# Slot table by rows and a transpose, scatters and weight copies in small parts, row fetches further ahead

**Profiler page.** How to read it: one execution, slowest core, us unless ns; L and a number is a source line. 1 busy time by engine, 2 the same in 40 slices (tenths; PEclk the granted TensorE clock), 3 DMA queues, 4 the chain that set the end, 5 groups by cost and what they waited for, 6 DMA issues and landing times.

```text
span 2402.0 us, 31207 instructions; the slowest of 8 cores (2341.4 to 2402.0 us)
## 1 busy us (share of the span) xinstructions
PE 1793.2 (75%) x9706; PEld 791.3 (33%) x9886; DVE 1071.8 (45%) x1961; ACT 872.5 (36%) x1050; POOL 432.5 (18%) x491
## 2 busy tenths in 40 slices
PE   0589878879959999881498877756557576777899
PEld 0244345544313233220132233323223233333344
DVE  4563356654449878860377622222212222223221
ACT  1125434431348888870488722111112121222100
POOL 1000134431000000027100012111121112111342
PEclk9999989999979999995699988888878788888999
DMA  8112522252466666670423434343563535432586
GB/s 183 51 30 38 93 62 87 84 117 67 111 133 103 101 76 105 105 96 1 9 36 36 172 105 133 142 123 124 149 149 110 149 132 157 133 97 67 154 262 188
DMA packets 114572, 256.40 MB, mean 107 GB/s; under 512 B 42976, under 2 KB 59872, under 8 KB 109424
## 3 DMA queue, kind: packets, MB, share of 16 engines
q0 software_dynamic: 67168, 150.80, 32.2%
q1 hardware_dynamic: 47248, 103.60, 13.0%
HBM read 278.57 MB, written 79.39 MB: 149 GB/s over the span
## 4 chain that ended last, share of the span: by engine, by line
PE 48%; DMA 18%; issue 9%; ACT 9%; DVE 8%; another core or an unknown queue 4%; POOL 2%; SPq 1%; DVEq 0%; ACTq 0%; POOLq 0%
DMA arena<-xn_d,arena 14%; ACT arena L1185 8%; PE ps L956 6%; PE ps L858 5%; PE ps L993 5%; PE ps L942 4%; PE ps L607 4%; PE ps L924 4%; PE ps L847 3%; PE ps L914 3%; DMA arena<-x 3%; PE ps L833 3%; PE ps L584 2%; PE ps L759 2%
## 5 line engine op out<-in xcount | busy, mean ns | idle before, releaser
L1185 ACT ACTIVATE arena<-ps 128x1024 bf16<-128x1024 f32 x512 | 510.9, 1026 | 213.5 <-PE ps L847 106.2
L1557 DVE TENSOR_TENSOR arena<-arena 128x1024 bf16<-128x1024 bf16 x512 | 347.8, 687 | 173.1 <-ACT arena L1185 114.8
L858 PE MATMUL ps<-arena 128*65 128x512 bf16 x1024 | 322.1, 397 | 75.4 <-DVE arena L1528 44.1
L847 PE MATMUL ps<-arena 64*128 64x512 bf16 x1024 | 202.4, 392 | 92.3 <-issue 49.0
L1607 DVE CAST arena<-ps 128x1024 bf16<-128x1024 f32 x94 | 115.1, 1224 | 329.3 <-PE ps L942 329.3
L956 PE MATMUL ps<-arena 128*128 128x512 bf16 x987 | 254.8, 410 | 7.8 <-DVE arena L1589 2.9
L914 PE MATMUL ps<-c_idb,arena 128*128 128x128 bf16 x752 | 71.7, 252 | 250.2 <-DMA arena<-xn_d,arena 249.4
L1070 ACT COPY arena<-ps 128x1024 bf16<-128x1024 bf16 x94 | 95.1, 1012 | 271.6 <-PE ps L914 268.9
L924 PE MATMUL ps<-arena 128*128 128x512 bf16 x748 | 187.1, 394 | 7.5 <-ACT arena L1070 7.0
L463 POOL DMA_INDIRECT arena<-wexp_d,arena x47 | 47.8, 1017 | 726.6 <-PE ps L942 618.6
L956 PEld LDWEIGHTS ps<-arena 128*128 128x128 bf16 x1024 | 108.1, 106 | 154.6 <-issue 56.6
(11 more groups left out here) (183 smaller groups left out, 2135.5 us busy)
## 6 DMA issues: line engine op xcount, KB each, us to landing
wexp_d<-wexp POOLq DMA_DIRECT2D x16, 1536.0 KB
rows_d<-arena SPq DMA_DIRECT2D x94, 256.0 KB, 2.0
arena<-x SPq DMA_DIRECT2D x32, 512.0 KB, 4.4
arena<-erel_d SPq DMA_DIRECT2D x16, 992.0 KB, 8.1
x_d<-arena SPq DMA_DIRECT2D x16, 512.0 KB, 3.6
arena<-x_d SPq DMA_DIRECT2D x16, 512.0 KB, 19.0
yp_d<-arena SPq DMA_DIRECT2D x16, 512.0 KB, 5.0
arena<-yp_d SPq DMA_DIRECT2D x16, 512.0 KB
```

The lines of the kernel that those rows point to most:

```text
L847: k = e.matmul(bank(2 * (s % 2) + h2), kb_[hp % 2][r, kc * 128:(kc + 1) * 128], qb_[hp % 2][r, qb * 512:(qb + 1) * 512], start=True, stop= ...
L858: k = e.matmul(bank(4 + h2)[0:65], v1[:, kc, hd * VW:hd * VW + 65], attn[s % 4][:, h2 * 512:(h2 + 1) * 512], start=(kc == 0), stop=(kc == 15))
L1185: e.activation(attn[s % 4], ps[:, (s % 2) * 1024:(s % 2) * 1024 + 1024], AF.Exp).then_inc(a_ex, 1)
L1557: e.tensor_tensor(av_, av_, est[hp % 2][:, :, f0:f0 + 512], ALU.mult).then_inc(d_bm, 1)
```

**Starting point.**

- median of 3 runs: 2404.73 us (2396.2 to 2405.97)
- profiled execution, its own time: 2403.51 us
- its span (slowest core), and the fastest core's: 2402.0 us, 2341.4 us
- PE busy: 1793.2 us (75%)
- VectorE, ScalarE, GpSimd busy: 1071.8, 872.5, 432.5 us
- mean granted TensorE clock, slowest core: 0.901
- DMA: 256.40 MB, mean 107 GB/s
- chain that ended last: PE, DMA: 48%, 18%
- of it the row fetches from xn_d: 14%

**Task.**

```python
scores = jnp.einsum('bhid,bhjd->bhij', q, k) / jnp.sqrt(jnp.float32(dk))
attn = jax.nn.softmax(scores + bias[None], axis=-1)
out = jnp.einsum('bhij,bhjd->bhid', attn, v)
...
shared_out = jax.nn.silu(sg) * su @ shared_down_w.T
topk_idx, w, _scores = _route(xf, router_w, correction_bias)
combine = jnp.zeros((S, E), xf.dtype).at[jnp.arange(S)[:, None], topk_idx].add(w)
g = jnp.einsum('sc,ech->esh', xf, gate_w)
u = jnp.einsum('sc,ech->esh', xf, up_w)
h = jax.nn.silu(g) * u
hw = h * combine.T[:, :, None]
routed = jnp.einsum('esh,ehc->sc', hw, down_w)
return (shared_out + routed).reshape(B, T, C)
```

**Modification.** The slot table and the token numbers become floats. The table is read back as 94 rows of 128, transposed on TensorE at step 500 of attention and cast to integers by VectorE at step 502. The 16 weight copies become 48 of a third each, one every 7 steps over six pairs of heads; the 64 scatters go out four at a time, 16 times, three steps behind a copy, in the fifth and sixth of these pairs; the last pair's projection weights no longer wait for `d_idx`. Row buffers go from 3 to 6, and `xgather` runs two half blocks further ahead. The first value product of a query block is issued one step later, together with the second.

```diff
@@ sync_prog
-        e.dma_start(out=xidx[:, 0:NTL], in_=slot_d.ap().rearrange("(n p) o -> p (n o)", p=128),
-                    allow_slow_non_contiguous=True).then_inc(sl_z, 16)
+        e.dma_start(out=tabr, in_=slot_d.ap().rearrange("(n p) o -> n (p o)", p=128)).then_inc(sl_z, 16)
@@ gpsimd_prog
-        def copy_w(x, s):
+        def copy_w(i, s):
             e.wait_ge(a_ex, s)
-            e.dma_start(out=wexpd_r[x], in_=wexp_r[x]).then_inc(wc_cp, 16)
+            e.dma_start(out=wexpd_r[i // 3][:, i % 3, :], in_=wexp_r[i // 3][:, i % 3, :]).then_inc(wc_cp, 16)
+
+        def scatter(t, s):
+            e.wait_ge(a_ex, s)
+            if t == 0:
+                e.wait_ge(sl_z, 16)
+                e.wait_ge(d_slot, 1)
+            for k in range(4):
+                e.indirect_dma_start(out=slot_d.ap(), out_offset=bass.IndirectOffsetOnAxis(ap=slot_k[:, k * 16 + t:k * 16 + t + 1], axis=0),
+                                     in_=tokid[:, t:t + 1], in_offset=None).then_inc(sl_st, 16)
...
-            if hp == NP - 1:
-                e.wait_ge(d_idx, 1)
             e.dma_start(out=wkp[hp % 2], in_=wk1_r[hp]).then_inc(wk_ld[hp % 2], 16)
             e.dma_start(out=wqp[hp % 2], in_=wq1_r[hp]).then_inc(wq_ld[hp % 2], 16)
-            if hp < 6:
-                for i in range(3):
-                    copy_w(3 * (hp - 1) + i, 64 * (hp - 1) + 8 + 18 * i)
-            elif hp == 6:
-                copy_w(15, 64 * 5 + 8)
-                e.wait_ge(sl_z, 16)
-                e.wait_ge(d_slot, 1)
-                for t in range(NT):
-                    for k in range(4):
-                        e.indirect_dma_start(out=slot_d.ap(), out_offset=bass.IndirectOffsetOnAxis(ap=slot_k[:, k * 16 + t:k * 16 + t + 1], axis=0),
-                                             in_=tokid[:, t:t + 1], in_offset=None).then_inc(sl_st, 16)
+            if hp == NP - 1:
+                break
+            for i in range(8):
+                copy_w(8 * (hp - 1) + i, 64 * (hp - 1) + 8 + 7 * i)
+                if hp >= 5:
+                    scatter(8 * (hp - 5) + i, 64 * (hp - 1) + 11 + 7 * i)
...
         def xgather(n):
-            if n >= 3:
-                e.wait_ge(p_tx, n - 2)
-            e.indirect_dma_start(out=xg[n % 3], out_offset=None, in_=xn_d.ap(),
-                                 in_offset=bass.IndirectOffsetOnAxis(ap=xidx[:, n:n + 1], axis=0)).then_inc(xg_ld[n % 3], 16)
+            if n >= 6:
+                e.wait_ge(p_tx, n - 5)
+            e.indirect_dma_start(out=xg[n % 6], out_offset=None, in_=xn_d.ap(),
+                                 in_offset=bass.IndirectOffsetOnAxis(ap=xidx[:, n:n + 1], axis=0)).then_inc(xg_ld[n % 6], 16)
...
-        wgather(0)
         xgather(0)
         xgather(1)
+        wgather(0)
+        xgather(2)
+        xgather(3)
         wgather(1)
         for n in range(2, NTL):
-            xgather(n)
+            if n + 2 < NTL:
+                xgather(n + 2)
             if n % 2 and n // 2 + 1 < NW:
                 wgather(n // 2 + 1)
@@ pe_l1
-            if s >= 2:
+            first = s >= 16 and (s - 2) % 16 == 0 and s < 512
+            if s >= 16 and (s - 2) % 16 == 1 and s < 513:
+                av(s - 3)
+            if s >= 2 and not first:
                 av(s - 2)
...
+            if s == XSTEP:
+                e.wait_ge(sl_z, 32)
+                e.wait_ge(d_kq, 64)
+                e.transpose(bank(6)[:, 0:NTL], tabr, ident_f32[0:NTL, 0:NTL]).then_inc(p_rk, 1)
@@ dve_l1
+            if s == XSTEP + 2:
+                assert routed
+                e.wait_ge(p_rk, 2)
+                e.tensor_copy(xidx, bank(6)[:, 0:NTL]).then_inc(d_xi, 1)
```

More of the change, by code:

```diff
@@ L68, in prep_weights @@
     w["ctab"] = tab
-    w["ctok"] = np.ascontiguousarray((np.arange(16)[None, :] * 128 + np.arange(128)[:, None]).astype(np.int32))
-    w["zslot"] = np.zeros((NTL, 128), dtype=np.int32)
+    w["ctok"] = np.ascontiguousarray((np.arange(16)[None, :] * 128 + np.arange(128)[:, None]).astype(np.float32))
+    w["zslot"] = np.zeros((NTL, 128), dtype=np.float32)
     w["sgwT"] = np.ascontiguousarray(g("L1_ffn_shared_gate_w").T)
@@ L94, in build_program @@
     din("router_wT", (C, 16)); din("corr_bias", (16,))
-    din("wexp", (E * 128 * 3, 2048)); din("ctab", (128, 144)); din("ctok", (128, 16), mybir.dt.int32)
-    din("zslot", (NTL, 128), mybir.dt.int32)
+    din("wexp", (E * 128 * 3, 2048)); din("ctab", (128, 144)); din("ctok", (128, 16))
+    din("zslot", (NTL, 128))
     din("sgwT", (C, HS)); din("suwT", (C, HS)); din("sdwT", (HS, C))
@@ L105, in build_program @@
     rows_d = nc.dram_tensor("rows_d", [NTL * 128, C], BF16, kind="Internal")
-    slot_d = nc.dram_tensor("slot_d", [NTL * 128, 1], mybir.dt.int32, kind="Internal")
+    slot_d = nc.dram_tensor("slot_d", [NTL * 128, 1], F32, kind="Internal")
     yp_d = nc.dram_tensor("yp_d", [T, C], F32, kind="Internal")
@@ L167, in build_program @@
     ctab = small(144); n_i = ctab[:, 0:48]; k_i = ctab[:, 80:96]; p_far = ctab[:, 128:129]
-    tokid = small(16).bitcast(I32); slot_k = small(64).bitcast(I32); w_k = small(64)
+    tokid = small(16); slot_k = small(64).bitcast(I32); w_k = small(64)
     e_n = small(48); new_n = small(48)
@@ L228, in build_program @@
     psel = sm[:, 0:256]; ws = sm[:, 256:272]; kord = fv(201, 256)
+    tabr = fv(199, 128)[0:NTL]
     ksf = ksall.rearrange("p t h -> p (t h)"); mskb = ksf.bitcast(BF16)
@@ L236, in build_program @@
     wu = [bv_(148.5 + 8 * i, 2048).rearrange("p (c q) -> p c q", c=8) for i in range(2)]
-    xg = [bv_(132 + 2 * i, C) for i in range(3)]
+    xg = [bv_(120 + 2 * i, C) for i in range(6)]
     xgT = [bv_(138 + 2 * i, C) for i in range(2)]
@@ L278, in build_program @@
     yp_st = [sem("yp_st%d" % i) for i in range(4)]; ring_ld = [sem("ring_ld%d" % i) for i in range(2)]
-    xg_ld = [sem("xg_ld%d" % i) for i in range(3)]; rw_st = [sem("rw_st0"), sem("rw_st1")]
-    rg_ld = [sem("rg_ld%d" % i) for i in range(3)]; yt_ld = [sem("yt_ld%d" % i) for i in range(3)]; yo_st = [sem("yo_st%d" % i) for i in range(3)]
+    xg_ld = [sem("xg_ld%d" % i) for i in range(6)]; rw_st = [sem("rw_st0"), sem("rw_st1")]
+    rg_ld = [sem("rg_ld%d" % i) for i in range(3)]; yt_ld = x_ld[0:3]; yo_st = x_ld[3:6]
     bv1_ld = sem("bv1_ld")
@@ L295, in build_program @@
     p_lg = sem("p_lg"); d_lg = sem("d_lg")
-    p_v1 = sem("p_v1"); d_v1 = sem("d_v1"); p_rk = sem("p_rank"); d_mb = sem("d_maskb"); d_rv = sem("d_rankev"); d_slot = sem("d_slots"); d_idx = sem("d_index"); a_sig = sem("a_sig"); p_kq = sem("p_kq"); d_kq = sem("d_kq")
+    p_v1 = sem("p_v1"); d_v1 = sem("d_v1"); p_rk = sem("p_rank"); d_mb = sem("d_maskb"); d_rv = sem("d_rankev"); d_slot = sem("d_slots"); d_idx = sem("d_index"); d_xi = sem("d_xidx"); a_sig = sem("a_sig"); p_kq = sem("p_kq"); d_kq = sem("d_kq")
     p_s = sem("p_s"); a_ex = sem("a_exp"); d_bm = sem("d_relmul"); p_av = sem("p_av"); d_oe = sem("d_oevac"); p_ot = sem("p_ot")
@@ L395, in sync_prog @@
                 if t >= 3:
-                    e.wait_ge(yo_st[t % 3], 16 * (t // 3))
+                    e.wait_ge(yo_st[t % 3], 32 + 16 * (t // 3))
                 e.dma_start(out=yt[t % 3], in_=yp_r[t]).then_inc(yt_ld[t % 3], 16)
         for i in range(3):
-            e.wait_ge(yo_st[i], 16 * (6 if i == 0 else 5))
+            e.wait_ge(yo_st[i], 32 + 16 * (6 if i == 0 else 5))
     def gpsimd_prog(e):
@@ L470, in gpsimd_prog @@
         shared_w(1)
-        e.wait_ge(sl_z, 32)
+        e.wait_ge(d_xi, 1)
         e.wait_ge(d_idx, 1)
@@ L640, in build_program @@
     RSTEP = 16 * 11 + 12
+    XSTEP = 500
     def pe_l0(e):
@@ L909, in tr @@
         def tr(n):
-            e.wait_ge(xg_ld[n % 3], 16 * (n // 3 + 1))
+            e.wait_ge(xg_ld[n % 6], 16 * (n // 6 + 1))
             if n >= 2:
@@ L913, in tr @@
             for ci in range(8):
-                m = e.transpose(bankb(3 + n % 2)[:, ci * 128:(ci + 1) * 128], xg[n % 3][:, ci * 128:(ci + 1) * 128], ident_bf[:])
+                m = e.transpose(bankb(3 + n % 2)[:, ci * 128:(ci + 1) * 128], xg[n % 6][:, ci * 128:(ci + 1) * 128], ident_bf[:])
             m.then_inc(p_tx, 1)
@@ L1637, in dve_moe @@
             e.wait_ge(p_y, t + 1)
-            e.wait_ge(yt_ld[t % 3], 16 * (t // 3 + 1))
+            e.wait_ge(yt_ld[t % 3], 32 + 16 * (t // 3 + 1))
             b = 2 * (t % 4)
```

**Forecast.** The prediction took PE and ScalarE together to bound attention, and PE with the row fetches it waits for to bound the half blocks. 80 + 25 + 205 = 310 us gave 2095 us, range 2025 to 2190 us.

**Outcome.** Run time went down by 7.5%.

The changed kernel takes 2220.31 us (median of 4 runs, 2208.62 to 2237.73) against 2403.28 us: ratio 0.9249, 95% interval 0.9184 to 0.9313. It is faster by 183 us where 310 were forecast, and outside the range. The profiled execution took 2237.73 us; its slowest core, core 1, spans 2236.2 us, the others 2183.0 to 2232.0 us.

A forecast was written before the change was run, and what follows sets the result against it.

The forecast's parts named there:

- The row fetches: Half blocks: PE waits 241.8 us for rows fetched behind 1.5 MB of weights; issuing two half blocks further ahead gains net 205 us.
- the return as waits for weights: Half blocks: part of the time saved on row waits comes back as waits for weights, then least ahead; no separate size.
- the pause at the down weights: Around half block 40: part of the time saved on row waits comes back as waits for down weights; no separate size.
- Late first values: Attention: PE waits 44.1 us for the previous block's evacuation; one step of delay hides most, but ScalarE is nearly full: 25 us.
- The scatters: Attention: ScalarE idles 91.8 us in seven waits during 64 successive scatters behind a weight copy; spreading them takes back 80 us.
- The last of these waits, 24.6 us: Attention: last of ScalarE's seven waits during the 64 scatters, said to cover the table read by single elements.
- The way to slower: Spread scatters queue behind copies, 16 groups cost 144 us against 92, row waits become equal weight waits: about 2455 us; slower 0.02.
- The other half of that case: Half blocks, in the strongest way to slower: the waits for rows turn into equal waits for weights.
- The three terms: Forecast gains: 80 us from the scatters, 25 us from late first values, 205 us from row fetches; sum 310 us.

**Why the prediction was half right.**

The main cause of the gain is the earlier issue of the row fetches. With that part alone the kernel takes 2168 to 2172 us, 232 us less than before. The main cause of the miss is the spread scatters: with the earlier fetches and the late value products but the old burst of scatters the kernel takes 2142.2 us, with the whole change 2220.3.

- *The row fetches, forecast net 205 us.* Right, and a little small. Before, the fetch for the next half block was issued right behind a fetch of expert weights, and PE waited 241.8 us for rows. After, it waits 1.8 us for rows and 75.1 us for weights. The mean granted clock of the stage rose from 0.84 to 0.94, and the stage went from 883 to 654 us. The forecast named the return as waits for weights and the pause at the down weights. The longest wait after, 21.2 us, ends at 1753.7 us, in that place. That the clock rose because the gaps went is inferred, and no run held it fixed; but in the changed kernel's 60 us with PE busy for 1.82 of them the granted clock was 0.54, and 1.00 in full attention.
- *Late first values, forecast 25 us.* Right in kind, a little large: 18 us alone (9 to 27). The wait of 44.1 us that the forecast started from was that of one core, with one stall of 10.6 us from the scatters in it; the other seven cores had 32.1 to 34.0 us. With the late products alone 12.3 to 19.8 us were left, and 17.5 to 22.5 us of waiting for the value products came up on ScalarE, as the forecast said it might.
- *The scatters, forecast a gain of 80 us.* This step failed: "Four scatters every seven steps leave the queue time to drain". The change made attention end 74 us later. Spreading was thought to help since the stall was laid to the length of the burst. The runs put two things in its place. First, a scatter of 128 elements of 4 bytes holds up the other engines whether it comes in a burst or in fours. Left alone on an all but idle DMA (share 0.01 to 0.02), four at a time, the scatters still gave ScalarE 54.6 us of waits that nothing in the profile explains. With the writes skipped 5.9 us were left, and with elements of 64 bytes 7.4. Second, spread scatters meet the copies that were put between them. The 4 KB packets of the copies took 2.91 us each and not 0.39, the next projection weights waited in the same queue up to 77 us, and PE with them. Moving the copies away won 39 us. Leaving the scatters out won 179.
- *What there was to win.* Without any scatter attention ended at 1238 us (median of the cores), with the old burst at 1336 and with the spread groups at 1410. Of the 98 us between the first two some 18 belong to the late products, so the burst did cost about the 80 us that the forecast wanted back. Spread, the same 64 scatters cost 172 us: the cost lay in the scatters and what stood beside them, and not in their standing close together.
- *"The last of these waits, 24.6 us, covers the read of the table by single elements."* Wrong, and it could have been read from the trace before, in these two lines. The wait ends at 1170.65 us, and the read is issued at 1222.34 us and lands 18.3 us later, with nothing waiting for it until attention ends at 1367 us. The read by rows had nothing to win.

```profile
1170.65 2.96 ACT L1185 ACTIVATE arena<-ps 128x1024 bf16<-128x1024 f32 x3 [24.58 <-remote]
...
1222.34 0.38 SPq L377 DMA_DIRECT2D arena<-slot_d  x1
```

- *The way to slower.* The forecast's worst case had a part of the mechanism: each group of scatters held behind a copy and holding the engines, 144 us in place of 92, so 52 us lost. Attention did worse: it lost 74 us although the late products gave it some 18, so about 92 us. The forecast gave a slower kernel 2 chances in 100, with no row that said what one group of scatters costs. The other half of that case, waits for weights as long as those for rows, did not come: 75 against 242 us. The gain of the fetches alone kept the kernel from being slower.

The three terms by the ratios to the kernel before: 232 us from the fetches, some 19 more with the late products on top (0.9035 to 0.8956), and some 70 lost again with the rest (0.8956 to 0.9249, at least 28 by the ends of the intervals): 181 us are left, and 183 were seen. Against the forecast gains of 205, 25 and 80 us the last term missed by 150 us, and the fetches gave back 27.

The Trainium skill, page "DMA: Bandwidth & Descriptors", section "Specifications", says that below 512 bytes the DMA engines do read-modify-write. The runs agree that small writes are dear. Yet elements of 64 bytes, also below 512, left only 7.4 us of remote wait against 54.6, so what was paid here hardly follows that limit, and no run shows the read-modify-write itself. The same page, section "Anatomy of one DMA — SWDGE (gpsimd) path", says that a completion waits until its writes have landed, which can take surprisingly long in HBM. That fits the projection weights that came up to 77 us late, and no run here shows it by itself.

What stays open: why writes of 4 bytes hold up engines that use no DMA, once for 14 us in which not one DMA packet of the core started; size against spacing of the elements; and, within the 70 us, how much is the spreading itself and how much the meeting with the copies, since no run has spread scatters beside whole copies.

**What to carry to other kernels.**

When one queue carries both bulk transfers and the small ones that the next step needs, issue the small ones of the steps ahead before the bulk: that was worth 232 us, and it needed only three more buffers. Before spreading a burst, find out what one piece of it costs by itself: here each piece held up the engines, and spreading put other transfers in between. Where a scatter of 4 byte elements holds up the engines, try wider elements (64 bytes took most of it away here), and put nothing urgent behind it in the queue. A wait read from one core can hold a stall of another kind: compare the cores before it becomes a term of a sum.

**What was not expected of the hardware.**

- Scatters of 4 byte elements to DRAM held up engines that use no DMA: ScalarE started on finished score products 13.6 us late in the longest case, and waited 54.6 us in eight such waits, while the DMA share was 0.01 to 0.02 in stretches with nothing but scatters, and no packet started in the longest wait. With elements of 64 bytes it was 7.4 us in all.
- 4 KB packets of the copies took 0.39 us alone and 2.91 us mixed with such scatters, whose own packets took 0.06 us. Larger packets did not help: the same bytes in 105 packets and not 451 took 1140 us of the DMA engines' time and not 1314.
- Cores differ: before, the burst cost cores 4 to 7 54.0 to 91.8 us of remote waits, and cores 0 to 3 only 7.3 to 19.6 us, with 30.9 to 48.3 us for `Wk` in their place.
